# A retention and mixture-of-experts kernel: the load of the experts' weights placed later, and one exponential of ScalarE placed earlier

### Which function is being tuned?

```python
xn = _layernorm(x, axis=-1)
# retention
Q = xpos_rotate(xn @ WQ); K = xpos_rotate(xn @ WK); V = xn @ WV
QKD = einsum('bihd,bjhd->bhij', Q, K) * D[None]      # D: causal decay, one rate per head
s = group_norm(einsum('bhij,bjhd->bihd', QKD, V), gamma, beta, h) @ WO
# experts
logits = x_flat @ gate_w.T + gate_b                  # x_flat: rows of xn
top_w, sel = jax.lax.top_k(logits, 2)
rw = jax.nn.softmax(top_w, axis=-1)
combine = jnp.sum(one_hot(sel, 8) * rw[..., None], axis=1)
h = gelu(einsum('th,ehf->tef', x_flat, w1) + b1)
y = einsum('tef,efh->teh', h, w2) + b2
g = silu(einsum('te,teh->th', combine, y))
out = x + s * g
```

### What was edited?

The queue of SyncE also waits until nine pairs' results are kept (slots 0 to 8) before it loads the experts' weights. The exponential of ScalarE stands in slot -2, ahead of the copy of V, and a square root of one element per row stands right behind it; its result is not read.

```diff
+LOOPED = 9
...
+        rootless = sb("rootless", [P, 1])
...
             eng.wait_ge(sem("routed"), 1)
+            eng.wait_ge(sem("s_kept"), LOOPED)
             eng.dma_start(stage[:, :, 0:FF], w1.rearrange("e d f -> d e f")).then_inc(sem("staged"), 16)
             for e in range(NE):
                 eng.dma_start(stage[:, e, FF:W1W], b1[e].rearrange("(c p) -> p c", p=P),
...
-            def slot(i, q):
+            def slot(i, q, between=None):
...
                 if last:
                     s_out(n)
+                if between:
+                    between()
                 if front:
                     v_out(n + 4, q % 2)
...
-            slot(-1, 2)
+            def odds_exp():
+
+                eng.wait_ge(sem("choices"), 4)
+                eng.activation(ew[:], m2[:], ACT.Exp).then_inc(sem("exp_kept"), 1)
+                eng.activation(rootless[:], T("eps"), ACT.Sqrt).then_inc(sem("roots_loaded"), 1)
+
+            slot(-1, 2, odds_exp)
             slot(-1, 3)
-            eng.wait_ge(sem("choices"), 4)
-            eng.activation(ew[:], m2[:], ACT.Exp).then_inc(sem("exp_kept"), 1)
             eng.wait_ge(sem("counts"), 1)
             eng.activation(cnt[:], BST[0:NT, 0:NE], ACT.Copy).then_inc(sem("counts_kept"), 1)
```

### What did one profiled run look like?

The page is one execution under the profiler, slowest core; times in us unless marked ns, Lnnn a source line. Parts: engine busy times, 40 slices in busy tenths (PEclk is TensorE's granted clock), DMA queues, the critical chain, the costliest instruction groups (busy, mean ns, idle before and its releaser), DMA issues.

```text
span 617.1 us, 23955 instructions
## 1 busy us (share of the span) xinstructions
PE 513.4 (83%) x8787; PEld 449.4 (73%) x8787; DVE 427.2 (69%) x1217; ACT 338.1 (55%) x932; POOL 332.9 (54%) x372
## 2 busy tenths in 40 slices
PE   4867998799999999988899999999999998885000
PEld 3755766577777777766799999999999998784000
DVE  6958789699999999999444444444444457553676
ACT  5753766467777777766455444445554455454221
POOL 7730078777777777750146666566666556433000
PEclk9995899889999999999899999999999999998555
DMA  8860003932222222223167777777777768883996
GB/s 237 266 89 18 12 20 119 248 114 79 70 71 70 70 81 72 71 78 135 59 226 254 252 250 244 246 257 257 255 250 255 249 228 288 291 293 120 309 291 210
DMA packets 85563, 108.02 MB, mean 175 GB/s; under 512 B 13430, under 2 KB 67969, under 8 KB 85392
## 3 DMA queue, kind: packets, MB, share of 16 engines
q1 hardware_dynamic: 72784, 86.41, 44.5%
q0 software_dynamic: 8416, 17.13, 8.5%
q10 hardware_dynamic: 4320, 3.93, 2.0%
HBM read 33.61 MB, written 23.32 MB: 92 GB/s over the span
## 4 chain that ended last, share of the span: by engine, by line
PE 50%; DVE 27%; issue 11%; DMA 6%; SPq 3%; ACT 2%; DVEq 1%; POOL 0%; ACTq 0%; POOLq 0%
PE bank L1174 19%; PE bank L1183 18%; DVE xall L783 9%; DMA work<-y_d 4%; DVE rstd L767 4%; DVE t L758 3%; DVE t L754 2%; PE bank L1164 2%; DVE sg L748 2%; PE bank L1043 1%; PE bank L995 1%; DVE bst L693 1%; PE bank L977 1%; PE bank L1059 1%; SPq L297 1%
## 5 line engine op out<-in xcount | busy, mean ns | idle before, releaser
L467 POOL DMA_INDIRECT y_d<-work,yi x135 | 131.8, 976 | 142.9 <-DVE work L906 112.5
L445 POOL DMA_INDIRECT xs_d<-work,posu x128 | 124.8, 975 | 39.4 <-issue 38.7
L1174 PE MATMUL bank<-work 128*128 128x256 f32 (+1 forms) x632 | 133.6, 355 | 8.1 <-issue 7.1
L1183 PE MATMUL bank<-work 128*128 128x128 f32 x1080 | 133.6, 275 | 0.4 <-DVE work L900 0.4
L1183 PEld LDWEIGHTS bank<-work 128*128 128x128 f32 x1080 | 126.8, 192 | 0.6 <-DVE work L900 0.6
L1174 PEld LDWEIGHTS bank<-work 128*128 128x128 f32 x632 | 104.7, 192 | 19.7 <-issue 8.9
L900 DVE TENSOR_TENSOR work<-bank,work 128x256 f32<-128x256 f32 (+1 forms) x79 | 30.5, 386 | 123.9 <-PE bank L1183 122.4
L640 ACT ACTIVATE work<-bank,work 128x256 f32<-128x256 f32 (+1 forms) x316 | 113.9, 450 | 0.1
L633 ACT ACTIVATE work<-bank 128x256 f32<-128x256 f32 (+1 forms) x79 | 27.8, 353 | 128.7 <-PE bank L1164 128.7
L783 DVE TENSOR_TENSOR xall<-bank,tab 128x512 f32<-128x512 f32 x128 | 78.9, 674 | 0.0
L517 ACT ACTIVATE qz<-bank,tab 128x256 f32<-128x256 f32 x128 | 50.2, 475 | 27.9 <-PE bank L1030 27.9
(11 more groups left out here) (149 smaller groups left out, 774.4 us busy)
## 6 DMA issues: line engine op xcount, KB each, us to landing
work<-stagef SPq DMA_DIRECT2D x79, 578.0 KB, 3.6
work<-y_d SPq DMA_DIRECT2D x16, 512.0 KB, 5.3
work<-xs_d SPq DMA_DIRECT2D x56, 133.0 KB, 3.0
xall<-in_x SPq DMA_DIRECT2D x17, 256.0 KB, 4.0
out<-work SPq DMA_DIRECT2D x16, 256.0 KB, 3.3
xin<-s_all ACTq DMA_DIRECT2D x30, 128.0 KB
xall<-in_x SPq DMA_DIRECT2D x12, 320.0 KB, 4.1
tab<-tables SPq DMA_DIRECT2D x1, 2242.0 KB, 11.1
```

The source lines that it names most:

```text
L445: eng.indirect_dma_start(xs_d, bass.IndirectOffsetOnAxis(ap=posu[:, t, k:k + 1], axis=0), xn[:, t, :], None).then_inc(sem(f"rows_sent{j % ...
L467: eng.indirect_dma_start(y_d, bass.IndirectOffsetOnAxis(ap=yi[:, b, s:s + 1], axis=0), yb[:, b, s, :], None, bounds_check=TOPK * TOK - 1, ...
L1174: mm(BS[c][:, par * ET:par * ET + rows], wb[:, b, c * P:(c + 1) * P], xT[:, par, 0:rows], start=True, stop=True).then_inc(sem("layer1"), 1)
L1183: ins = mm(bank[:, s * DM:(s + 1) * DM], hT[:, par, c, s * P:(s + 1) * P], wb[:, b, W1W + c * DM:W1W + (c + 1) * DM], start=(c == 0), stop ...
```

### How long did it take before?

| | before |
|---|---|
| time, median of 3 runs | 615.05 us (614.7 to 615.23) |
| profiled execution | 618.95 us, span 617.1 us |
| PE busy | 513.4 us (83%) |
| DVE busy | 427.2 us (69%) |
| ACT busy | 338.1 us (55%) |
| POOL busy | 332.9 us (54%) |
| DMA packets | 108.02 MB, mean 175 GB/s |
| DMA queue q8, kind instruction | 24 packets, 0.39 MB |
| DMA queue q14, kind instruction | 19 packets, 0.16 MB |

### What happened to the run time?

The edit saved 0.59% of the run time.

The changed kernel takes 612.79 us, median of 7 runs (610.7 to 613.12), against 614.99 us for the kernel before, 7 runs (613.4 to 616.94). The ratio is 0.9941, 95% interval 0.9915 to 0.9966: 3.6 us faster, at least 2.1 and at most 5.2. The ratio compares all runs of both kernels; the two medians alone lie 2.2 us apart. The forecast was 607 us. The profiled execution after took 612.79 us (span 611.0), that before 618.95 us (span 617.1), so the two profiles are 6.2 us apart (6.1 in span).

What follows compares the result with a forecast made beforehand. VectorE was taken to set settled slots, TensorE close behind, and the retention's end the experts' start. The sum was 615.05 - 7.9 (slots 4 to 6) - 0.1 (slot 0) = 607 us, range 604.5 to 611.3 us.

Steps and rivals of the forecast that it cites:

- That the stops are fetches of instructions: TensorE's first loop pass: stops of 3.26 and 2.29 us read as instruction fetches queued behind the weights' packets.
- The gain in its place: Slots 4 to 6: 9.3 us above three settled slots, of which 7.9 us would go with the later load.
- two stops of 0.7 us: TensorE's first loop pass: two short stops would stay after the change, 1.4 us in all.
- The clock's dips: Slots 4 and 6: granted clock 0.87 and 0.79, part of about 3.8 us that follows the stops.
- My rival: TensorE's first pass: stops cost the same whatever the DMA engines do, 5.5 us stay, near 611 us; no separate chance given.
- the retention's end sets the experts' start, so this goes through to the end: From retention to experts: the 7.9 us saved in slots 4 to 6 would reach the kernel's end.
- the baseline: Whole kernel: 615.05 us, the time from which the 7.9 and 0.1 us were subtracted.
- The exponential: Slots -2 and 0: moved into ScalarE's idle 3.35 us; slot 0 gains 0 to 0.3 us, counted as 0.1.
- The other side: Settled slots: load slows them, 9.3 us as before plus 2 us on top of staying stops, 617 us; slower 0.05.

### Why the prediction missed its size

**The main cause of the outcome.** The kernel is 3.6 us faster (2.1 to 5.2) since the 4.7 MB of experts' weights no longer load beside TensorE's first pass through its retention loop. There TensorE stopped twice in the middle of rows of like matmuls, 3.26 and 2.29 us, waiting for nothing that the profile shows; now one stop of 1.36 us is left, and slots 4 to 6 take 23.1 us in place of 30.3 (a slot is the stretch in which the retention finishes one pair of token tiles; TensorE's loop starts with slot 4). With the load put back at its old place and also left at the new one, the stops (3.54 and 2.30 us) and the old time (ratio to the kernel before 1.0005) came back; with the load's place changed alone, the ratio was 0.9934; with the exponential's place alone, 1.0006. The load itself costs nothing later: under it slots 9 to 11 take 6.8 to 7.1 us.

**That the stops are fetches of instructions** stands on more than their place and their answer to DMA traffic. The traces hold every DMA packet with its start and end, and 24 of queue q8 are of kind instruction, 16,384 bytes each (0.39 MB). The retention has 22 stops of 0.5 us and more without a visible cause in the eight profiles, and each of them ends 1.3 to 1.6 us after such a packet has ended. The packet for slot 4 starts 6.8 to 7.4 us into that slot in the four profiles in which the weights load beside slot 4, and 2.3 to 2.5 us into it in the four in which they load later; the packet itself lasts no longer (0.95 to 1.03 us beside the load, 1.19 to 1.53 us without). So a fetch beside the load starts late, and TensorE runs out of instructions meanwhile. What holds the start back is not seen, since no record tells when the packet was asked for; that it queues behind the load's packets stays an inference. The Trainium skill, page "Runtime: NRT & Kernel Launch", section "Instruction fetch mechanics", says that an engine's instructions are refilled in 16 KiB blocks through a DMA queue of its sequencer, and calls the cost of a block's boundary mostly hidden. The size of q8's packets agrees with it (those of q14 are 8,192 bytes). Of the cost the traces show that it is not always hidden: the stop in slot 5 lasts 1.4 us without a load, and the stops of slots 4 and 5 last 2.0 to 4.1 us beside one. In the settled slots there is next to nothing to fetch, one packet of q8 in all between slot 6 and 275 us in each profile.

**The gain in its place: right.** I said that slots 4 to 6 were 9.3 us too long, by fetches that are held up by the load, and that 7.9 us would go. In the two profiles 7.2 us went. Over the four profiles with an early load (the kernel before twice, the load at both places, and the exponential's place alone: 30.3, 31.9, 30.8 and 32.4 us, mean 31.35) and the two with a late one (the kernel after and the load's place alone: 23.1 and 23.5, mean 23.3) it is 8.05 us. I had expected two stops of 0.7 us to stay and it was one of 1.4 us and none in slot 4; that the sum is the same is luck. The clock's dips went with the stops, as I had it: the granted clock was 0.87 and 0.79 in slots 4 and 6 and is 1.00. My rival, that the stops are the first pass's own cost whatever the DMA engines do, gave 611 us and so came nearer to the time, but by luck: it let 5.5 us of stops stay, and 1.4 us stayed.

**The step that failed: "the retention's end sets the experts' start, so this goes through to the end".** Of the 7.9 us, 3.6 us were measured at the end (2.1 to 5.2). In the profiles, outside slots 4 to 6, the kernel takes 584.3 us with the early load (mean of four) and 587.0 us with the late one (mean of two): 2.7 us of the 8.05 are given back. The largest part that has a name is 1.3 us in slots 29 to 31 (16.6 against 17.9 us). The loads of the experts' first four tiles are released by GpSimd, which scatters the rows and then works out the map of the tiles; its work did not move with the retention. The retention did move, by 7.7 us, and so TensorE entered the code behind its loop while these loads were on their way. Its stop there grew from 0.51 to 1.93 us, and slot 29, 5.2 to 5.6 us long in the four early profiles, took 6.9 and 6.6 us. With the third and fourth of these loads held back the stop was 0.55 us and the slot 5.5 us; slots 29 to 31 together took 0.7 to 0.95 us less. The rest in these slots is the granted clock: it dips to 0.66 and 0.67 in slot 30 with the late load (5.1 for 4.8 us), and to 0.75 in slot 31 in the two profiles of the kernel before (6.8 for 6.1 us). It is the mechanism of slots 4 to 6 once more, in a place that I had looked at only to see whether the tiles would be there in time.

The other 1.4 us lie in slots 7 to 28 (0.7), behind the retention (0.5) and ahead of slot 4 (0.15). Of the 0.7, 0.6 us are in slots 26 to 28 (21.3 against 21.95 us, but 20.5 to 22.0 among the early profiles), beside GpSimd's map of the tiles, which stretches some of VectorE's operations there. All this is from few profiles: the whole 2.7 us are no more than what one profile of the kernel before differs from the next (583.8 and 586.8 us outside slots 4 to 6). Only the stop in slot 29 is tied to its cause by a run.

**A second step, of which less is shown: the baseline.** I took the excess from a profiled execution of 618.95 us and subtracted it from a median of 615.05 us. In slots 4 to 6 that execution was the shortest of the four with an early load, so the excess was no accident of it; outside them it took 586.8 us, and the next three 583.1 to 583.8 us. From its own time the sum gives 618.95 - 7.9 = 611 us, near the 612.79 us measured, but that is luck too: for the other three early profiles (617.59, 616.15 and 617.3 us), less what each has above 23.3 us in slots 4 to 6, it gives 608.2 to 609.0 us. So the baseline alone does not explain the miss; it adds to what is given back.

**What stays open.** The six profiles (four early, two late) give a net gain of 5.35 us in span (615.65 against 610.3). The runs give less: 615.9 us is the mean of the 46 runs of the kernel before in three comparisons and 612.2 us that of 13 runs with the late load, 3.65 us apart, and the ratio says 2.1 to 5.2 us. So of the 4.4 us that are missing from 8.05, 2.7 us are given back outside slots 4 to 6, and 1.7 us are what the profiles show as gain and the runs do not. The runs of the kernel before, with the ten of its repetition, spread from 613.0 to 619.75 us, those with the late load from 610.7 to 613.84 us. There is no profile of an execution of the kernel before near 613 us, so whether slots 4 to 6 were shorter in it or the rest is not known. Nor is it known whether the load's size or its many small packets hold up the fetches.

**The exponential: not contradicted.** I had counted 0.1 us, as slot 0 is set by TensorE's scores and not by the root. With the exponential's place changed alone the ratio was 1.0006 (0.9983 to 1.0030). So little cannot be told from nothing in these runs. The root of slot 0 no longer has a table load in front of it and starts 6.7 us ahead of the slot's end in place of 6.3.

**The other side** did not come: I had said that the load might slow settled slots by 2 us. It did not: slots 9 to 11 took 20.8 us under the load and 20.8 us without it in the kernel before.

### What carries over to other kernels?

In this kernel a large load did its harm beside TensorE's first pass through new code, a loop's first turn or the code behind it; the same load beside the settled loop was free. When one stage is pulled forward, look for side work that is tied to something else, and ask beside which code it will now run. Check how far the profiled execution is from the median before an excess read from it is subtracted from the median. A stop inside a row of like matmuls can be held against the times of the packets of kind instruction.

### What did the runs show of the hardware?

TensorE's stops stand at fixed places of the program, and the load decides how long they last. In slot 5 the stop stood between the same two matmuls in every profile: 1.36 to 1.39 us with no load beside it, 1.95 to 2.52 us in the load's later part, 3.84 us beside its beginning. In slot 4 it stood 5 matmuls before the end of the same row, 3.26 to 4.08 us beside the load, and without a load there was none: the packet had ended 1.7 us or more before that row's last matmuls.

GpSimd's work on the map of the tiles stretches VectorE's operations in some executions and not in others: the kernel before itself took 1.23 us for the sum of two tiles in SBUF beside it in one execution and 0.69 us in the next. In the kernel after the sum took 1.22 us beside it (the next one 0.69 us), and in the kernel with the exponential moved alone 0.69 us, where it came later against GpSimd's steps. Timeline of the kernel after:

```profile
264.54 0.97 POOL L454 TENSOR_TENSOR tcmp<-tab,full_upto 128x448 f32<-128x448 f32 x1
264.85 1.22 DVE L769 TENSOR_TENSOR qf<-t 128x512 f32<-128x512 f32 x1
...
273.28 0.69 DVE L769 TENSOR_TENSOR qf<-t 128x512 f32<-128x512 f32 x1
```

Timeline of the kernel with the exponential moved alone:

```profile
265.72 1.80 POOL L455 TENSOR_SCALAR tcmp<-tcmp 128x632 f32<-128x632 f32 x1
266.35 0.69 DVE L768 TENSOR_TENSOR qf<-t 128x512 f32<-128x512 f32 x1
```

The first started 0.31 us into a GpSimd operation with two inputs, and the second 0.63 us into one with a single input. The Trainium skill, page "SBUF — State Buffer", section "Who interferes with whom", says that a VectorE instruction with two inputs in SBUF contends with a GpSimd instruction that reads SBUF. The first pair agrees; in the second pair both conditions hold too, and the 0.69 us shows no wait. Spans on GpSimd are rough, and no run was made to separate the cases.
